# Attention scores from row tiles of the unmasked queries, and two shared tiles of the first mixture placed behind the routed ones

### What does this kernel compute?

```python
x = x + tanh(g_xattn[0]) * quantised_product(layernorm(x), ctx)
x = x + tanh(g_ffn[0])   * mixture0(layernorm(x))   # 8 experts, 2 per token, hidden 341, and a shared one
x = x + tanh(g_xattn[1]) * attention(layernorm(x), ctx, ctx)
x = x + tanh(g_ffn[1])   * mixture1(layernorm(x))   # the same form, hidden 224

def attention(q, k, v):       # viewed as 32 heads (4 batches x 8) of 32 channels, 256 positions
    attn = softmax(einsum('bct,bcs->bts', q * scale, k * scale))
    return einsum('bts,bcs->bct', attn, v)
```

### What does the change do?

Attention: the masked copies of queries and values are gone. A score product takes the 32 partitions of its own head, of queries and of keys, straight from the normalised x and the context; the values come straight from the context. Work goes in 16 units of two heads (half a tile) rather than 32 single heads: one maximum over two PSUM banks, four exponentials, eight transposes. Loops are unrolled, the three chains that compute the inverse deviations are two, and the addition of attention to x goes from VectorE to GpSimd.

First mixture: only shared tiles 0 to 5 come ahead of the routed tiles. Tiles 6 and 7 come behind: the up product of tile 6 ahead of the last routed down product, and the rest after it. They have buffers and semaphores of their own. The second mixture keeps its 8 tiles in front.

```diff
-    def __init__(self, ..., gated_input, rank_at, ...):
+    def __init__(self, ..., gated_input, early, rank_at, ...):
+        self.early, self.late = early, NT - early
+        self.fewest, self.most = FEWEST - self.late // 2, MOST - self.late // 2
...
-        L = [Layer(0, ..., False, 0, 3, (9, 16, 22, 27), (25, 28)),
-             Layer(1, ..., True, 1, 5, ...)]
+        L = [Layer(0, ..., False, NT - 2, 0, 3, (9, 16, 22, 27), (25, 28)),
+             Layer(1, ..., True, NT, 1, 5, ...)]
...   GpSimd
-            def next_queries(b, half):
-                pool.wait_ge(s_psum, b * (2 * QUADS) + (half - 1) * QUADS)
-                pool.wait_ge(q_normed, b * 2 + (half + 1))
-                g.tensor_tensor(qs[half], rows[0][:, ...].unsqueeze(1).to_broadcast([P, QUADS, D]),
-                                of_head[:, :].unsqueeze(2).to_broadcast([P, QUADS, D]), ALU.mult).then_inc(q_staged, 1)
+            sum_pairs(L[0], 0, 2)
+            pool.wait_ge(q_normed, 2)
+            sum_pairs(L[0], 2, NT)
+            for i in range(NT):
+                pool.wait_ge(attn_ready, i + 1)
+                g.tensor_tensor(x[:, i, :], x[:, i, :], attn[i % 2], ALU.add).then_inc(attn_added, 1)
...   ScalarE
-            for i in range(2):
-                act.wait_ge(q_normed, i + 1)
-                for h in range(QUADS):
-                    s.activation(qs[i][:, h, :], q_first[i], ACT.Copy, scale=of_head[:, h:h + 1]).then_inc(q_first_ready, 1)
+            def exps(u):
+                act.wait_ge(negmax_ready, u + 1)
+                at_least(act, pT_psum, 2 * (u - 1))
+                at_least(act, inverted, u // 2 - 1)
+                for n in range(QUADS):
+                    last = s.activation(probs[u % 2][:, n, :], ps[u % 2 * 2 + n // 2][:, n % 2 * S:(n % 2 + 1) * S],
+                                        ACT.Exp, bias=negmax[u % 2][:, n:n + 1],
+                                        accum_out=expsum[u // 2 % 2][:, u % 2 * 2 + n // 2, n % 2:n % 2 + 1])
+                last.then_inc(exp_done, 1)
...   TensorE
+                def late_up(i):
+                    par, tok = i % 2, l.early + i
+                    at_least(pe, l.late_h, i - 1)
+                    for k in range(KB):
+                        for bank, at, n in [(2 * par, 0, H), (2 * par + 1, H, H)]:
+                            last = mm(ps[bank][:, 0:n], xT[:, k, tok * P:(tok + 1) * P], cols(shared, k * l.per_kb + at, n),
+                                      start=(k == 0), stop=(k == KB - 1))
+                    last.then_inc(l.late_up, 1)
...
                 def step(t):
-                    if t + 1 == NT:
+                    if t + 1 == l.early:
                         pe.wait_ge(l.routed_in, 16 * (E // 2))
                         pe.wait_ge(l.slots_ready, 1)
-                        transpose_x(NT)
+                        transpose_x(l.early)
...
                     transpose_h(t + 1)
                     down(t, before_t)
+                    if l.late:
+                        late_up(0)
                     down(t + 1, w)
...
                 routed_pairs(pe, l, 1, step, finish)
+                for i in range(1, l.late):
+                    late_up(i)
+                    late_transpose(i - 1)
+                    late_down(i - 1)
+                if l.late:
+                    late_transpose(l.late - 1)
+                    late_down(l.late - 1)
...
-            for i in range(NT - 2):
+            for i in range(2):
                 pe.wait_ge(pairs_summed, i + 1)
                 stay_busy(4)
+            pe.wait_ge(var_ready, 3)
+            stay_busy(8)
...
-            def scores(g, h):
-                for t in range(2):
-                    last = mm(ps[h][:, t * S:(t + 1) * S], qs[g.par][:, h, t * P:(t + 1) * P], keys[:, bass.ds(g.t * S, S)],
-                              start=True, stop=True)
+            def scores(u):
+                i = u // 2
+                pe.wait_ge(q_normed, i + 1)
+                if u == 0:
+                    pe.wait_ge(ctx_n_in, 16)
+                at_least(pe, exp_done, u - 1)
+                for t in range(2):
+                    for h in range(u % 2 * 2, u % 2 * 2 + 2):
+                        r = slice(h * CH, (h + 1) * CH)
+                        last = mm(ps[h][:, t * S:(t + 1) * S], xn[r, i, t * P:(t + 1) * P], keys[r, i * S:(i + 1) * S],
+                                  start=True, stop=True)
...
+            scores(0)
+            scores(1)
+            for u in range(2, 2 * NT):
+                scores(u)
+                if u % 2 == 0 and u >= 4:
+                    values(u // 2 - 2)
+                turn(u - 2)
+            turn(2 * NT - 2)
+            values(NT - 2)
+            turn(2 * NT - 1)
+            values(NT - 1)
...   VectorE
+            def maximum(u):
+                dve.wait_ge(s_psum, u + 1)
+                at_least(dve, exp_done, u - 1)
+                v.tensor_reduce(negmax[u % 2][:, :], score[:, u % 2 * 2:u % 2 * 2 + 2, :].rearrange(
+                    "p h (t s) -> p (h t) s", t=2), AX.X, ALU.max, negate=True).then_inc(negmax_ready, 1)
...
+            for i in range(2):
+                prepare(i)
+            add_late(L[0], L[0].late - 1)
             rstd(1.0 / CH, 3, slice(0, 2))
-            normalise(3, lambda i: q_first[i], q_normed, range(2))
+            normalise(3, row_of, q_normed, range(2))
+            prepare(2)
+            maximum(0)
+            prepare(3)
+            prepare(4)
+            maximum(1)
+            prepare(5)
+            prepare(6)
+            maximum(2)
+            drain(0)
+            prepare(7)
...
-            rstd(1.0 / CH, None, slice(2, 4), first_maxima)
...
-            rstd(1.0 / CH, None, slice(4, NT), first_group)
+            rstd(1.0 / CH, None, slice(2, NT), among_waits)
+            normalise(4, row_of, q_normed, range(2, 4))
+            for u in range(4, 2 * NT):
+                maximum(u)
+                if u % 2 == 1:
+                    invert(u // 2 - 1)
+                drain(u - 2)
+                if u % 2 == 0:
+                    finish(u // 2 - 2)
+                if u in (4, 6):
+                    normalise(4, row_of, q_normed, range(u, u + 2))
+                if u % 2 == 1 and u >= 7:
+                    dve.wait_ge(attn_added, (u - 5) // 2)
+                    statistics((u - 7) // 2)
```

More of the change, by code:

```diff
@@ L117, in __init__ @@
         self.y_psum, self.shared_added, self.y_ready = own("y_psum"), own("shared_added"), own("y_ready")
+        if self.late:
+            self.late_up, self.late_silu, self.late_h, self.late_hT_psum, self.late_hT, self.late_y, self.late_added = (
+                own(n) for n in ("late_up", "late_silu", "late_h", "late_hT_psum", "late_hT", "late_y", "late_added"))
 def build(nc, A):
@@ L157, in build @@
         hbuf = [carve(HP) for _ in range(2)]
+        lateU, lateH, lateT = ([home[:, i * HP:(i + 1) * HP] for i in range(2)]
+                               for home in (quant.bitcast(F32)[:, 0:2 * HP], quant.bitcast(F32)[:, 2 * HP:4 * HP],
+                                            rows[1][:, 0:2 * HP]))
+        lateT = [t.rearrange("p (c t) -> p c t", c=3) for t in lateT]
         logitsT = sU[0][:, 0:2 * P]
@@ L173, in build @@
         keys = ctx_n[:, :, :, :].rearrange("p b k s -> p (b k s)")
-        vs = [rows[1][:, (4 + i) * D:(5 + i) * D].rearrange("p (k w) -> p k w", k=2) for i in range(2)]
-        weight = rows[1][:, 6 * D:7 * D]
-        attn = rows[1][:, 7 * D:8 * D]
+        weight, attn = ([rows[1][:, (4 + 2 * n + i) * D:(5 + 2 * n + i) * D] for i in range(2)] for n in range(2))
         ident, ones, before = sb("ident", [P, P]), sb("ones", [P, P]), sb("before", [P, P])
@@ L259, in last_of @@
             eng.wait_ge(l.slots_ready, 1)
-            return eng.value_load(more_pairs[0:1, 0:1], min_val=0, max_val=MOST - FEWEST) + FEWEST
+            return eng.value_load(more_pairs[0:1, 0:1], min_val=0, max_val=MOST - FEWEST) + l.fewest
         def routed_pairs(eng, l, t, step, finish):
-            for n in range(t, 2 * FEWEST):
+            for n in range(t, 2 * l.fewest):
                 step(n)
             last = last_of(eng, l)
-            for q in range(FEWEST, MOST + 1):
-                if q < MOST:
+            for q in range(l.fewest, l.most + 1):
+                if q < l.most:
                     with eng.If(last > q):
@@ L310, in load_pairs @@
                 for n in range(RING):
-                    sp.wait_ge(l.scattered[n], ((last - (NT // 2 - 1) + (1 if n < 2 else 0)) >> 1) * 16)
+                    sp.wait_ge(l.scattered[n], ((last - (l.early // 2 - 1) + (1 if n < 2 else 0)) >> 1) * 16)
                 for j in range(NT // 2):
@@ L405, in dispatch @@
                 pool.wait_ge(l.rows_stored, 32)
-                for t in range(NT, NT + AHEAD):
+                for t in range(l.early, l.early + AHEAD):
                     gather(l, t)
@@ L413, in where_rows @@
                 def where_rows(t):
```

(145 more changed lines are left out.)

260 lines of the change are left out of this document (82 added, 178 removed).

### Where does the old version spend its time?

How to read it: one execution, slowest core, us unless ns; L and a number is a source line. 1 busy time by engine, 2 the same in 40 slices (tenths; PEclk the granted TensorE clock), 3 DMA queues, 4 the chain that set the end, 5 groups by cost and what they waited for, 6 DMA issues and landing times.

```text
span 365.6 us, 5516 instructions
## 1 busy us (share of the span) xinstructions
PE 279.8 (77%) x1541; PEld 201.3 (55%) x1541; DVE 205.3 (56%) x546; ACT 126.0 (34%) x347; POOL 113.1 (31%) x148
## 2 busy tenths in 40 slices
PE   0105669999999999999277599997689599999700
PEld 0004456676777777776165377775546466666400
DVE  2999748932333333335299977756668533444433
ACT  2552644122211212122065477774642132322100
POOL 3000610061054444523342224200101437674532
PEclk9999689999999999999779999999999999999955
DMA  6999970021022121110610000000110122232173
GB/s 225 430 425 419 425 325 0 0 74 30 0 59 69 61 71 60 60 44 31 185 76 1 0 3 2 0 0 3 73 44 0 35 69 83 92 100 74 60 257 104
DMA packets 9695, 37.19 MB, mean 102 GB/s; under 512 B 2752, under 2 KB 3776, under 8 KB 8384
## 3 DMA queue, kind: packets, MB, share of 16 engines
q1 hardware_dynamic: 4464, 24.70, 17.1%
q0 software_dynamic: 4224, 12.06, 10.0%
q10 hardware_dynamic: 976, 0.02, 0.1%
HBM read 28.66 MB, written 8.13 MB: 101 GB/s over the span
## 4 chain that ended last, share of the span: by engine, by line
PE 43%; DVE 21%; issue 13%; POOL 9%; DMA 7%; ACT 3%; SPq 0%; POOLq 0%; DVEq 0%; ACTq 0%
PE bank L752 16%; PE bank L771 9%; POOL yd L397 5%; PE bank L857 5%; PE bank L871 3%; DMA tmp<-yd 3%; PE bank L760 2%; POOL rows L389 2%; DVE quant L931 2%; DMA x<-in_x 2%; PE bank L885 2%; DVE tmp L931 2%; DVE st L935 2%; DVE x L1353 2%; PE bank L712 2%
## 5 line engine op out<-in xcount | busy, mean ns | idle before, releaser
L752 PE MATMUL bank<-W,tmp 128*128 x232 | 79.7, 479 | 0.0
L771 PE MATMUL bank<-W,tmp 128*128 (+1 forms) x272 | 67.4, 380 | 0.0
L397 POOL DMA_INDIRECT yd<-tmp,goes_to x38 | 37.5, 987 | 70.0 <-DVE tmp L1304 69.7
L1297 DVE COPY tmp<-bank 128x384 f32<-128x384 f32 (+1 forms) x38 | 18.8, 494 | 70.2 <-PE bank L760 70.1
L752 PEld LDWEIGHTS bank<-W,tmp 128*128 128x128 f32 x232 | 41.2, 190 | 18.9 <-issue 6.9
L771 PEld LDWEIGHTS bank<-W,tmp 128*128 128x128 f32 x272 | 47.6, 190 | 4.4
L389 POOL DMA_INDIRECT rows<-xn,comes_from x38 | 36.7, 965 | 38.0 <-DVE comes_from L1271 22.3
L556 ACT ACTIVATE tmp<-bank 128x341 f32<-128x341 f32 (+1 forms) x36 | 15.6, 434 | 67.7 <-PE bank L752 67.6
L602 ACT ACTIVATE tmp<-bank,negmax 128x256 f32<-128x256 f32 x64 | 29.8, 472 | 18.5 <-DVE negmax L1376 18.4
L857 PE MATMUL bank<-ctx_n,W 128*128 (+1 forms) x128 | 33.5, 388 | 1.2 <-ACT tmp L602 1.1
L752 PE MATMUL bank<-W,xT 128*128 128x341 f32 (+1 forms) x96 | 32.7, 479 | 0.0
(11 more groups left out here) (171 smaller groups left out, 367.3 us busy)
## 6 DMA issues: line engine op xcount, KB each, us to landing
W<-in_w SPq DMA_DIRECT2D x4, 2132.0 KB, 22.1
W<-in_w SPq DMA_DIRECT2D x4, 1408.0 KB, 38.6
tmp<-yd SPq DMA_DIRECT2D x8, 512.0 KB, 6.5
xn<-rows POOLq DMA_DIRECT2D x4, 512.0 KB, 3.5
W<-in_w SPq DMA_DIRECT2D x1, 1066.0 KB, 10.5
ctx_t<-in_ctx_t SPq DMA_DIRECT2D x2, 512.0 KB, 5.9
x<-in_x SPq DMA_DIRECT2D x2, 512.0 KB, 8.1
ctx_n<-in_ctx_n SPq DMA_DIRECT2D x1, 1024.0 KB, 30.7
```

The source lines that it names most:

```text
L397: g.indirect_dma_start(out=l.yd, out_offset=bass.IndirectOffsetOnAxis(ap=goes_to[:, j:j + 1], axis=0), in_=yrow[t % RING], in_offset=None) ...
L752: last = mm(ps[bank][:, 0:n], tokens, cols(w, k * l.per_kb + at, n), start=(k == 0), stop=(k == KB - 1))
L771: last = mm(bank, hT[t % 2][:, c, :], cols(w, l.down + c * D, D), start=(c == 0), stop=(c == C - 1))
L1297: v.tensor_copy(hT[t % 2][:, 0:l.chunks, :].rearrange("p c t -> p (c t)"), ps[5][:, 0:l.chunks * P]).then_inc(l.hT_by_dve, 1)
```

### What were the times without the change?

| | before |
|---|---|
| time, median of 3 runs | 370.21 us (370.0 to 370.45) |
| the profiled execution's own time | 367.47 us |
| its span | 365.6 us |
| TensorE matmul busy | 279.8 us (77%) |
| VectorE busy | 205.3 us (56%) |
| ScalarE busy | 126.0 us (34%) |
| GpSimd busy | 113.1 us (31%) |
| mean granted clock of TensorE | 0.949 |
| chain that ended last: PE / DVE / issue / POOL / DMA | 43 / 21 / 13 / 9 / 7% |

### Did it help?

Change in run time: -3.7%.

The changed kernel takes 355.82 us, the median of 4 runs (355.23 to 357.18), against 370.11 us before in the same measurement (368.79 to 370.45, 4 runs). The ratio is 0.9626, with a 95% interval of 0.9589 to 0.9662. The kernel became 3.7% faster, 14 us.

A forecast was written before the change was run, and what follows sets the result against it. TensorE was taken to bound the first mixture and steady attention, VectorE the stretch between; -4.7, -7.8 and -3.5 us summed to -16 us, giving 354.2 us, range 348.5 to 359.5.

The forecast's parts named there:

- First mixture, -4.7 forecast: First mixture: two shared tiles leave the path ahead of the last scatter, -7.8 us; less two costs, net -4.7 us.
- a wait for the gathered rows: First mixture: gathered rows are wanted 7.8 us sooner, just after the slots are known; 1.2 us of waiting estimated.
- the price of a late up product: First mixture: the late up product ahead of the last down product costs some 1.9 of its 2.30 us.
- the rest of the late tiles would be free: First mixture: the remaining late-tile work fits behind the scatter and the 3.99 us load.
- Start of attention, -7.8 forecast: Loaded pairs to first values product: VectorE loses small operations and masked copies, 35.3 to 27.5 us, net -7.8 us.
- Steady part, -3.5 forecast: Attention, first to last values product: 35.5 us instead of 39.0, net -3.5 us.
- 5.7 us a tile: Steady attention: a tile takes 5.7 us instead of 7.16, with TensorE, VectorE and ScalarE all near 5.3.
- Overlap of row groups: Steady attention: if two row groups overlap, scores fall from 3.44 to some 1.8 us, TensorE to 5.4 a tile.
- If row groups do not overlap, the steady part gains nothing and the time is about 358: Steady attention: without row-group overlap no gain there, kernel about 358 us; no separate chance given.
- The second mixture did not change, as forecast: Second mixture: its time should not change.
- The way to a slower kernel, units that no longer overlap: Attention: serial scores and units not overlapping add some 20 us, kernel about 377 us; chance of slower 0.03.

### Why was the prediction right in its time and wrong in two of its parts?

The prediction was 354.2 us, range 348.5 to 359.5; 355.82 us was measured, 14 us less than before where 16 were forecast. The main cause of the measured outcome is in two parts that lie on the path one after the other. Taking the two shared tiles out from ahead of the last scatter is worth 5.8 us: with them put back and the new attention kept, the kernel took 361.58 us. The new attention is worth the other 8.1 us (369.7 to 361.58). The traces show its parts: from the first to the eighth product with the values it is 42.3 us instead of 47.8, from the load of the scattered rows to the first such product 28.9 instead of 30.5, and 0.9 us are lost behind attention. That is 6.2 of the 8.1 us. The rest stands in no kept trace; the traced execution of the kernel before was 2.6 us quicker than its median.

**First mixture, -4.7 forecast, -5.8 measured (-6.1 in the traces).** The forecast was that two shared tiles of 3.9 us leave the path, less a wait for the gathered rows and the price of a late up product. The mechanism was right. The load of the scattered rows begins at 169.90 us instead of 176.04. One term was mis-sized: I had allowed 1.2 us for TensorE waiting for the gathered rows, which were wanted 7.8 us sooner. There was no such wait. The first two routed tiles were transposed and the next up product began 0.41 us after the first transposes in both kernels (78.43 to 78.84 us; before 86.90 to 87.31). The late up product's price, forecast at 1.9 us, was 2.3: the last two scatters begin 3.59 us apart (163.81 and 167.40) instead of 1.30 (172.27 and 173.57). The chain of waits of the kernel before has these lines (L782 transposes of the gathered rows, L752 up product, L397 scatter):

```profile
86.90 0.41 PE bank L782 x2
87.31 2.37 PE bank L752 x8
...
172.27 0.97 POOL yd L397
173.57 2.41 DMA yd<-tmp,goes_to
```

Another 0.6 us of the 6.1 lie ahead of the moved tiles: a shared tile's up product that began at 60.72 us before begins at 60.10. The load's start is not that steady: in the four other kernels traced with this same first mixture it lies between 169.8 and 172.1 us. That the rest of the late tiles would be free was right: TensorE ends them within about half a microsecond of the landed load, at 174.4 us (the load landed at 173.9), and of the late work only the last addition to x, 0.39 us on VectorE, stands on the chain of waits.

**Start of attention, -7.8 forecast, -1.6 measured.** The forecast was that from the landed load to the first product with the values it takes 27.5 us instead of 35.3, as VectorE loses work. This step failed, by a misread row. I took the values product at 215.36 us for the first. It is the second: the first is at 206.52 us and not on the chain of waits, which shows only the work that released what came last. Counting them would have told: the chain has seven for eight tiles. So the stage before was 26.5 us from the landed load, not 35.3, and my estimate for after, 27.5 us, left nothing to gain against that; 24.9 us were measured. Cut at the second product in both kernels, the stage went from 35.3 to 32.7 us, 2.6 us and not 7.8; so for the stretch that the forecast had measured before, the estimate for after was 5.2 us too low. One chain of small operations and the masked copies are gone, but VectorE still has all eight sums, their statistics and four maxima to do there. It is busy 20.6 of 28.9 us from the start of the load, 23.9 of 30.5 before, and the last thing that the first values product waits for is its normalising of the third tile, whose scores stand ahead of that product. The 1.6 us measured from the start of the load are not shown to come from VectorE's lost work: with all 128 partitions in each score product the same stretch took 30.6 us, as before the change.

TensorE's clock was a suspect, and is worth little. In this stage it was granted 0.63 on average, 0.83 before. From 180 to 200 us it was 0.50, the level of 1.2 GHz; it had fallen between 175 and 180 us (0.75 on average), where TensorE stood still from 176.1 to 178.2. A unit of four score products takes 2.08 us there instead of 1.06. With TensorE kept busy by transposes of the identity the clock was 0.73 to 0.95 from 185 to 200 us, the stage 1.0 us shorter, and the kernel took 355.89 us, no less.

**Steady part, -3.5 forecast, -5.5 measured.** The forecast was 35.5 us instead of 39.0 from the first to the last values product, with 5.7 us a tile. The same misread row hid here from the other side: the 39.0 us were really from the second to the last; all eight span 47.8. From the second to the last it is 34.5 us after the change, 4.5 less. The other 1.0 us is in the first interval, 7.8 us instead of 8.8, in which the first values product still runs at the low clock. The 35.5 us came near the 34.5 by luck, as they do not follow from 5.7 us a tile: five intervals of 5.7 and the short last one of 3.4 make 31.9. And a tile does not take 5.7 us but 6.03 at best and 6.6 for the first ones. Overlap of row groups was forecast, and it is there, but less complete: scores take 2.19 us a tile where 1.8 was assumed (before, they took 3.65, where the forecast had four times 0.86, 3.44; it also put TensorE's work at 5.4 us a tile, where its own terms give 5.5). Transposes in groups of eight take another 2.06, so that TensorE's own work is 5.69 us a tile, and 0.34 us of each tile goes by while it waits for the exponentials.

That the score products became cheaper because row groups overlap is shown. With every score product on the same 32 partitions, a unit of four took 1.92 us instead of 1.06, and the kernel 367.34 us in one execution, beside 368.57 for the kernel before. The Trainium skill, in "TensorE: Matmul & The Clock Gate", section "Why this matters for your kernels", says that one product over 32 partitions takes as long as one over 128, and that the gain is that tiles in distinct row groups run at once. The runs here agree but for a tenth: 1.92 us for four products over 32 partitions one after another, 1.73 to 1.82 us for four over 128. Against full-height products the gain is small: with all 128 partitions in each score product the kernel took 358.9 us, 3.1 more than with 32. So the larger share of what attention gained, 8.1 less 3.1 us, is not from row groups. The traces show 2.6 us of these 5.0, all in the steady part. A tile took 6.88 us in that run, 7.16 before, as units of two heads mean fewer changes between scores and transposes: scores took 3.55 us of a tile instead of 3.65, transposes 1.89 instead of 2.06. And the first interval is shorter, 7.6 us in that run instead of 8.8: before, VectorE and then ScalarE are on the chain of waits from 207.43 to 213.2 us, and in that run TensorE alone is. No run takes back the removed copies, the joined chains of small operations or the addition on GpSimd one by one, so their shares are not known.

**The rest.** "If row groups do not overlap, the steady part gains nothing and the time is about 358" came near the time with scores over all partitions (358.9 us), but not for its reason: the steady part then still gained 2.6 us, and the stage ahead nothing. Where row groups really could not overlap, with 32 partitions that were the same ones for all, the time was 367.34 us. The second mixture did not change, as forecast (101.3 and 101.5 us). A cost that was not in the sum stands between attention and it: 0.9 us. TensorE's sixteen transposes of the identity ahead of the second mixture, which are on the chain of waits in both kernels, take 3.52 us instead of 1.97, and the clock is granted at 0.66 from 245 to 250 us, 1.00 before. This is not a fixed price of the change: with the order of the score products turned round, the same transposes took 1.97 us and nothing was lost there (10.0 us, 9.9 before). The way to a slower kernel, units that no longer overlap, did not come: from 220 to 230 us ScalarE is 7.94 and VectorE 7.25 of 10 us busy beside TensorE's 9.59.

The misread row put 8.8 us (206.5 against 215.4) into the wrong stage. The forecast gained 6.2 us too much ahead of the steady part and 2.0 too little in it. The first mixture gave 1.4 us more in the traces than forecast, and 0.9 us were lost behind attention: -16 becomes -12.3, and the traces differ by 12.1. The medians differ by 14.3, more than the traces do, as the profiled execution before, at 367.47 us, was a quick one against its median of 370.11. By the traces the forecast gained 3.9 us too much, by the medians 1.7. So the forecast of the time was near in part by luck: 4.2 us too much in attention stood against 1.4 too little in the first mixture, and the split of attention's share into its two stages was wrong.

### What carries over to other kernels?

Work that nothing behind it needs soon can be moved behind the last item that something waits for; here two tiles of 3.9 us each gave 5.8 us, as only one product of 2.3 us stood ahead of the last scatter, and a scatter and a load of 6.4 us together had left TensorE idle. In this kernel products over 32 partitions pay only where two row groups are in flight at once, and against full-height products two groups give 1.73 to 1.06, not half. Before a stage is measured on the chain of waits, count the events on it: one that nothing waited for last is not there, and the stage is then cut in the wrong place.

### What was not expected of the hardware?

When they follow each other, products that all take the same 32 partitions are a little slower than products over 128: 1.92 us for eight records against 1.73, 0.24 and 0.22 us each. With two row groups there is a record every 0.13 us.

The order in which the products of two row groups are written did not matter here: 1.07 us a unit with two products of one head named first, 1.06 with the heads in turn. The instructions built for TensorE stand in the order written. The Trainium skill, in "TensorE: Matmul & The Clock Gate", section "Part 3: Packing small matmuls — row/col tiling", says that products start and end strictly in their order. This unit does not fit that: four records of one head alone, 0.24 us each when they share their partitions, would keep the other head's back, and a strict order would give some 1.7 us by my estimate. The records run in pairs from the first on, and the measurement decides. What in TensorE brings the second head forward is not shown.

TensorE had half its clock for 20 us, in a stage in which VectorE is the limit. Raising it from 0.50 to between 0.73 and 0.95 for 15 of them gave 1.0 us there, in one trace of each, and nothing that these runs resolve in the whole.
